# Unread matmuls ahead of waits on TensorE, in a kernel of cross-attention and a gated recurrence

## The chip, the cores and the metric

The kernel runs on one core of one Trainium2 chip. The time is the device time of one execution, in microseconds (us); of several runs the median is given. Engines are named as in the profile: PE is TensorE (PEld its weight loads), DVE is VectorE, ACT is ScalarE, POOL is GpSimd, SP is SyncE, which issues the DMAs.

## What is computed

Two layers over 8 samples of 256 tokens by 512 channels, in float32. The first is a non-local attention block without a softmax: `y = theta(x) · phi(ctx) · g(ctx) / 512`, a 1x1 convolution, a batch norm and a residual. The second is a block of the RWKV kind: a layer norm, five mixes of each token with the one before, from which decay `w`, key `k`, value `v`, receptance `r` and gate `g` are made, then a recurrence in 32 heads of size 16,

```python
def step(s, inp):
    k_l, v_l, w_l, r_l = inp
    a = k_l[..., :, None] * v_l[..., None, :]
    out = jnp.einsum('bhs,bhst->bht', r_l, faaaa * a + s)
    return (a + w_l[..., None] * s, out)
```

then a norm by head, the gate, the output product `Wo`, a residual, a second layer norm, and a feed-forward part with a key `fWk`, a receptance `fWr` and a value `fWv`:

```python
rr = sigmoid(xr2 @ fWr.T); kk = square(relu(xk2 @ fWk.T)); x = x + rr * (kk @ fWv.T)
```

## The kernel before

All is written out by hand: each engine has a `program()`, a list of calls in the order in which that engine runs them, and semaphores between the engines. No planner sets the order; PE, DVE, ACT and POOL each work their list from top to bottom, so an instruction that waits holds up all behind it on its engine. The lists interleave up to three samples: the first layer and the mixes of sample u+1 (functions `a_...`), the recurrence of sample u (`b_...`) and the output part of sample u-1 (`c_...`, the fourth stage).

The recurrence inside blocks of 16 tokens is done by levels of 1, 2, 4, 8 tokens: POOL (`b_prods`, L2524 to L2544) multiplies receptances and keys of token pairs into `prod`, PE (`b_visit`, L572) sums them by head with blocks of ones into the 2048 columns of PSUM called `CHPA` (matmul at L591, 32x32 tiles, 16 matmuls of 2 instructions each in a visit), and the DVE (`b_weigh`, L1860) multiplies these sums with the values. Five visits for each sample, v = 0 to 4; for v = 0 the products are the DVE's, for v = 1 to 4 POOL's. A visit waits for `av_ready` (L581: the DVE has read the sums of the visit before out of `CHPA`), in some visits for one more semaphore (L583), and then for `prod_pool` (L585: POOL's products). `prod` is one buffer: POOL makes the products of the next visit only when PE has summed the last ones (`chunk_mm`).

The key of the fourth stage (`c_key`, L670) is 16 matmuls of 128x128 by 128x256 into `PC`, 2 PSUM banks of 512 columns; the first tile waits for each of the four parts of `xk2_ready`. These come from the DVE (`c_shift`, L1958): it waits for `xc_ready` (ACT has read the turned tiles out of `PC` into `xc`, L1370), subtracts (L1964), and mixes (L1968). The matmul instructions are recorded at the line of a helper: L513 `columns_tile` (key, value, receptance and gate, told apart by the weights' names), L520 `rows_part`, L643 `turn_rows_half`, L661 `c_wo`, L494 the mixes. A helper `keep_warm` (L371) issues four matmuls whose result nobody reads, once, at the start.

Of the kernel before, what the change touches and what calls it, by code (L numbers as in the profile page):

```python
# [10 lines left out]
P = 128  # L11
# [10 lines left out]
def build_xattn_rwkv(nc, x_d, ctx_d, shift_d, s0_d, chan_d, bnv_d, theta_b_d, pgb_d, thetaT_d, pgT_d, ww_d,  # L22
                     maa_w1_d, maa_w2_d, dec_w1_d, low_w_d, square_d, ident_d, ones16_d, half_d, out_d):
    B, L, C = x_d.shape
# [23 lines left out]
    with ExitStack() as ctx:  # L48
        def sb(name, shape):
            return ctx.enter_context(nc.sbuf_tensor(name, shape, F32))  # L50

        def ps(name, shape):
            return ctx.enter_context(nc.psum_tensor(name, shape, F32))

        def sem(name):
            return ctx.enter_context(nc.semaphore(name))
# [13 lines left out]
        sq_w = {n: sb("sq_" + n, [P, CT, C]) for n in SQUARE}  # L70
# [62 lines left out]
        PC = ps("PC", [P, 1024])  # L133
        CH, PA = CHPA[:, 0:1024], CHPA[:, 1024:2048]
# [20 lines left out]
        def cols(t):  # L155
            return t.rearrange("p (c t) -> p c t", c=CT)
# [31 lines left out]
        y_turned, ya_ready, yg_ready, wo_mm, x2_ready, bn2_stat, bn2_aggr, rstd2_ready, z2_ready, z2_turned, xc_ready = (  # L188
            sem(n) for n in ["y_turned", "ya_ready", "yg_ready", "wo_mm", "x2_ready", "bn2_stat", "bn2_aggr",
                             "rstd2_ready", "z2_ready", "z2_turned", "xc_ready"])  # L190
# [9 lines left out]
        def ahead(s):  # L200

            return s in AHEAD

        def layer1(s):

            if ahead(s):
                return PC, sqb, first_a[:, 0:C], first_a[:, C:C + CI], first_a[:, C + CI:C + CI + L], x_a
            return PA, zbuf, theta, att, wa, x

        def kept(s):  # L210

            if ahead(s):
                return x1_ahead, 16 * (AHEAD.index(s) + 1)
            return x1_kept, 16 * (1 + sum(1 for b in range(s) if not ahead(b)))

        def weighed(u, v):

            return sum(N_WEIGHED) * u + sum(N_WEIGHED[0:v])
# [148 lines left out]
        def _(pe):  # L367
            def keep_warm(bank, n):

                for _ in range(n):  # L370
                    pe.matmul(bank[:, 0:L], dec[:, 0:P], dec[:], start=True, stop=True)  # L371

            def a_phi_g(s, half, *free):
                out, c_in = layer1(s)[0], ctx_a if ahead(s) else ctx_t
                if half:
                    pass
                elif ahead(s):
                    pe.wait_ge(ctx_ahead, 16 * (AHEAD.index(s) + 1))
                    if s > AHEAD[0]:
                        pe.wait_ge(x1_ready, TT * s)  # L380
                else:
                    if s == 0:
                        pe.wait_ge(const_set, 3)
                        keep_warm(CH, 4)
                    pe.wait_ge(ctx_in, kept(s)[1])
                    if s == 0:
                        pe.wait_ge(w_pg, 16)
                for f in free:
                    pe.wait_ge(*f)
                for m in [2 * half, 2 * half + 1]:  # L390
                    for kt in range(TT):
                        mm = pe.matmul(out[:, m * 256:(m + 1) * 256], c_in[:, kt, m * P:(m + 1) * P], pgT[:, kt, :],
                                       start=(kt == 0), stop=(kt == TT - 1))
                if half:
                    mm.then_inc(pg_mm, 1)
# [112 lines left out]
            def columns_tile(out, mt, w, rhs, signal, ready, values):  # L508

                for kt in range(CT):  # L510
                    if mt == 0:
                        pe.wait_ge(ready, values[kt])
                    mm = pe.matmul(out[:, mt * L:(mt + 1) * L], w[:, kt, mt * P:(mt + 1) * P], rhs[:, kt, :],  # L513
                                   start=(kt == 0), stop=(kt == CT - 1))
                if mt % 2:
                    mm.then_inc(signal, 1)
# [55 lines left out]
            def b_visit(u, v, *free):  # L572

                if v == 0:
                    if u == 0:
                        pe.wait_ge(w_const, 32)
                    else:
                        pe.wait_ge(yn_ready, TT * u)
                    pe.wait_ge(prod_dve, 2 * (u + 1))
                else:  # L580
                    pe.wait_ge(av_ready, weighed(u, v))  # L581
                for f in free:
                    pe.wait_ge(*f)  # L583
                if v:
                    pe.wait_ge(prod_pool, sum(N_PRODS) * u + sum(N_PRODS[0:v + 1]))  # L585
                n = [L + P, L, CHUNK, CHUNK, CHUNK][v]
                for q in range(4):
                    rows = slice(32 * q, 32 * (q + 1))
                    for ct in range(CT):
                        o = 32 * ((q + ct) % 4)  # L590
                        mm = pe.matmul(CHPA[o:o + 32, ct * CHUNK:ct * CHUNK + n], ones16[rows, rows], prod[rows, ct, 0:n],  # L591
                                       start=True, stop=True)
                        if q == 3:
                            mm.then_inc(chunk_mm, 1)
# [75 lines left out]
            def c_key(c, mt):  # L670
                if mt % 2 == 0:
                    if c == 0:
                        pe.wait_ge(w_sq["fWk"], 16)
                columns_tile(PC, mt, sq_w["fWk"], cols(sqb[:]), fk_mm, xk2_ready, [CT * c + kt + 1 for kt in range(CT)])

            def c_receptance(c, t, part):
# [23 lines left out]

            def program():
                a_phi_g(0, 0)
                a_phi_g(0, 1)
                setup(0)
                a_phi_g(1, 0)
                a_phi_g(1, 1)
                a_theta(0)
# [31 lines left out]
                a_gate(0, 0)  # L739
                a_gate(0, 1)  # L740
                b_visit(0, 0, (xa_ready, 10))
                a_gate(0, 2)
                a_gate(0, 3)
                b_visit(0, 1)
                a_theta(2)
                a_ranks(1)
                a_wa(2)
                a_x1(2)
                a_first_mixes(1, (av_ready, 6))
                a_phi_g(3, 0)  # L750
                b_visit(0, 2, (mix_scaled, 12))
                a_decay(1)
                a_phi_g(3, 1)
# [53 lines left out]
                a_key(2, 3)  # L807
                b_visit(1, 4, (mix_scaled, 26))
                c_key(0, 0)
                c_key(0, 1)  # L810
                c_key(0, 2)
                c_key(0, 3)
                b_turn_k(1)
# [1938 lines left out]
```

## Time and profile before

| | us |
|---|---|
| median of 3 runs | 855.24 (852.11 to 855.69) |
| the profiled execution, whole | 851.14 |
| span of its instructions | 849.1 |
| PE busy in the span | 765.7 (90%) |
| DVE busy | 610.2 (72%) |
| ACT busy | 369.6 (44%) |
| POOL busy | 305.6 (36%) |
| mean granted clock of TensorE | 0.954 |

The span runs from the first to the last instruction of the program; some 2 us of the profiled execution lie around it. Busy times are unions, so PE's 765.7 us hold every moment in which a matmul was under way. The granted clock is the share of 2.4 GHz that TensorE got: 1.00 or 0.50 at any moment.

### The profile page before, as it was taken

To read this page: it belongs to the slowest core of one execution; us is meant where nothing else is said; L and a number is where in the kernel's file an instruction comes from. 1 tells how busy PE (TensorE), PEld (TensorE's weight loads), DVE (VectorE), ACT (ScalarE), POOL (GpSimd) and SP (SyncE) were. 2 spreads that over 40 slices of the span, in tenths; PEclk is the share of its full clock that TensorE was granted. 3 is DMA by queue.
4 is the path that set the end of the run, shared out by engine and by line. 5 is a ranking of instruction groups with operands and counts; after the bars stand their busy time and mean duration, and the time that the engine had idled before them with its cause. 6 is when DMAs were issued, how large, how long until landed. Compare 5 with 4: busy or idle time off the path is not lost. (4 is left out here: it accounts for less than half of the span.)

```text
span 849.1 us, 17971 instructions
## 1 busy us (share of the span) xinstructions
PE 765.7 (90%) x7386; PEld 518.7 (61%) x7386; DVE 610.2 (72%) x1118; ACT 369.6 (44%) x733; POOL 305.6 (36%) x297
## 2 busy tenths in 40 slices
PE   9599999689997899998998899978899999979867
PEld 6378568447773578546874468635677558437443
DVE  2376987779658977698468874687787898797541
ACT  1222338512582348422393345633277328426711
POOL 3034742473207620374205740056411842560000
PEclk9799999779998999999999999989999999998989
DMA  9920112000001001010010000110000010010000
GB/s 302 343 100 1 51 52 76 1 1 1 27 1 51 1 10 69 1 50 2 27 51 30 22 2 26 51 50 1 1 3 2 26 51 2 2 50 2 22 30 25
DMA packets 17025, 34.23 MB, mean 40 GB/s; under 512 B 2224, under 2 KB 3888, under 8 KB 16944
## 3 DMA queue, kind: packets, MB, share of 16 engines
q1 hardware_dynamic: 14048, 31.20, 10.4%
q10 hardware_dynamic: 2896, 1.89, 0.7%
q8 instruction: 58, 0.95, 0.5%
q14 instruction: 23, 0.19, 0.1%
HBM read 24.70 MB, written 8.39 MB: 39 GB/s over the span
## 5 line engine op out<-in xcount | busy, mean ns | idle before, releaser
L2522 POOL TENSOR_TENSOR xmix<-xmix,xa 128x512 f32<-128x512 f32 x80 | 98.3, 1254 | 146.0 <-DVE xmix L1775 146.0
L2544 POOL TENSOR_TENSOR prod<-RA,K 128x512 f32<-128x512 f32 x96 | 110.3, 1179 | 28.8 <-PE CHPA L591 21.6
L1775 DVE SCALAR_TENSOR_TENSOR xmix<-CHPA,chan,sx 128x256 f32<-128x256 f32 x128 | 52.9, 475 | 45.0 <-PE PB L494 23.7
L1860 DVE TENSOR_TENSOR av<-CHPA,vT 128x512 f32<-128x512 f32 (+1 forms) x128 | 73.0, 612 | 12.7 <-PE CHPA L591 12.6
L1344 ACT ACTIVATE st<-av,half 32x512 f32<-32x512 f32 x64 | 74.3, 1162 | 16.3 <-DVE av L1902 14.9
L513 PE MATMUL PC<-sqb,sq_fWk 128*128 128x256 f32 x256 | 67.2, 421 | 9.8 <-DVE sqb L1968 9.7
L513 PEld LDWEIGHTS PC<-sqb,sq_fWk 128*128 128x128 f32 x256 | 52.8, 212 | 25.8 <-DVE sqb L1968 12.9
L513 PE MATMUL PB<-xmix,sq_Wk 128*128 128x256 f32 x256 | 64.5, 405 | 3.0 <-ACT W L1246 3.0
L661 PE MATMUL PC<-sq_Wo,y 128*128 128x512 f32 x128 | 63.7, 653 | 3.4 <-DVE y L1938 3.1
L591 PE MATMUL CHPA<-prod,ones 32*32 32x512 f32 (+2 forms) x1280 | 43.9, 578 | 22.3 <-POOL prod L2536 14.2
L513 PEld LDWEIGHTS PB<-xmix,sq_Wk 128*128 128x128 f32 x256 | 50.1, 202 | 17.8 <-ACT W L1246 5.7
L1877 DVE TENSOR_REDUCE yred<-av 128x64 f32<-128x512 f32 (+1 forms) x96 | 60.8, 673 | 0.1
L513 PE MATMUL PB<-xmix,sq_Wv 128*128 128x256 f32 x256 | 59.3, 383 | 0.0
L520 PE MATMUL PC<-sq_fWv,kk 128*128 128x512 f32 x128 | 58.4, 601 | 0.0
L520 PE MATMUL PC<-sq_fWr,sxc 128*128 128x512 f32 x128 | 58.1, 598 | 0.0
L513 PE MATMUL PB<-xmix,sq_Wg 128*128 128x256 f32 x256 | 58.1, 381 | 0.0
L513 PE MATMUL PB<-xmix,sq_Wr 128*128 128x256 f32 x256 | 57.4, 380 | 0.0
L2556 POOL TENSOR_TENSOR K<-K,W 128x512 f32<-128x512 f32 x8 | 13.7, 1707 | 117.6 <-DVE prod L1802 117.6
L513 PEld LDWEIGHTS PB<-xmix,sq_Wg 128*128 128x128 f32 x256 | 47.9, 190 | 8.6 <-issue 1.8
L513 PEld LDWEIGHTS PB<-xmix,sq_Wr 128*128 128x128 f32 x256 | 48.2, 190 | 7.6 <-issue 0.7
L513 PEld LDWEIGHTS PB<-xmix,sq_Wv 128*128 128x128 f32 x256 | 47.5, 190 | 8.3 <-issue 2.3
L661 PEld LDWEIGHTS PC<-sq_Wo,y 128*128 128x128 f32 x128 | 26.0, 210 | 38.4 <-issue 31.4
(163 smaller groups left out, 1368.6 us busy)
## 6 DMA issues: line engine op xcount, KB each, us to landing
x<-x_rows SPq DMA_DIRECT2D x11, 512.0 KB, 3.4
x<-in_x SPq DMA_DIRECT2D x8, 512.0 KB, 3.8
x_rows<-x SPq DMA_DIRECT2D x8, 512.0 KB, 3.7
out_x<-x SPq DMA_DIRECT2D x8, 512.0 KB, 2.8
ctx_t<-in_ctx SPq DMA_DIRECT2D x5, 512.0 KB, 3.7
y<-in_ctx SPq DMA_DIRECT2D x3, 512.0 KB, 8.8
sq_Wk<-in_square SPq DMA_DIRECT2D x1, 1024.0 KB, 12.8
sq_Wv<-in_square SPq DMA_DIRECT2D x1, 1024.0 KB, 15.7
```

Source lines behind the costliest of these rows:

```text
L513: mm = pe.matmul(out[:, mt * L:(mt + 1) * L], w[:, kt, mt * P:(mt + 1) * P], rhs[:, kt, :], start=(kt == 0), stop=(kt == CT - 1))
L520: mm = pe.matmul(out[:, t * C:(t + 1) * C], lhs[:, kt, t * P:(t + 1) * P], w[:, kt, :], start=(kt == 0), stop=(kt == CT - 1))
L591: mm = pe.matmul(CHPA[o:o + 32, ct * CHUNK:ct * CHUNK + n], ones16[rows, rows], prod[rows, ct, 0:n], start=True, stop=True)
L661: mm = pe.matmul(PC[:, t * C:(t + 1) * C], y[:, t * C + kt * P:t * C + (kt + 1) * P], sq_w["Wo"][:, kt, :], start=(kt == 0), stop=(kt == C ...
L1344: act.activation(st[dst:dst + 32, :, q // 2, :, lo:lo + S], blocks, ACT.Copy, scale=half[src, 0:1]).then_inc(st_ready, 1)
L1775: i = dve.scalar_tensor_tensor(xmix[:, SLOT_OF[name], ct, :], src[:, ct * L:(ct + 1) * L], vec("maa_" + name, ct), sx[:, ct, :], ALU.add, ...
L1860: dve.tensor_tensor(by_pair(dst, h), by_pair(CHPA[:, ct * CHUNK:ct * CHUNK + nb * h * h], h), value, ALU.mult).then_inc(av_ready, 1)
L1877: dve.tensor_reduce(yred[:, lo:lo + n], by_pair(av[:, ct % 2, :], h), AX.X, ALU.add).then_inc(red_ready, 1)
L2522: pool.tensor_tensor(m, m, xa[:, ct:ct + 2, 1:L + 1], ALU.add).then_inc(mix_ready, 1)
L2544: pool.tensor_tensor(by_pair(prod[:, ct, :], h), r, k, ALU.mult).then_inc(prod_pool, 1)
L2556: pool.tensor_tensor(ke, ke, wfactor(h, 1), ALU.mult).then_inc(K_up, 1)
```

## The change

A new helper issues `n` matmuls on a full 128x128 piece of the weights `Wk` (in SBUF from the start), each into the first 256 columns of a PSUM bank; no instruction reads the result, and the bank's next use begins with `start=True`, which overwrites it. In each visit with v = 1 to 4, two of them go into the first columns of `CHPA` (its first half is called `CH`), behind the waits for `av_ready` and the further semaphore, ahead of the wait for `prod_pool`. Ahead of the first tile of the fourth stage's key, four go into `PC`, behind a wait for `xc_ready` that is new on PE. In all, 8 samples x 4 visits x 2 + 8 x 4 = 96 matmuls. Nothing is removed or moved.

```diff
+            def stream_unread(bank, n):
+
+                w = sq_w["Wk"]
+                for _ in range(n):
+                    pe.matmul(bank[:, 0:L], w[:, 0, 0:P], w[:, 0, 0:L], start=True, stop=True)
+
@@ b_visit
                 for f in free:
                     pe.wait_ge(*f)
                 if v:
+                    stream_unread(CH, 2)
                     pe.wait_ge(prod_pool, sum(N_PRODS) * u + sum(N_PRODS[0:v + 1]))
@@ c_key
                 if mt % 2 == 0:
                     if c == 0:
                         pe.wait_ge(w_sq["fWk"], 16)
+                    if mt == 0:
+                        pe.wait_ge(xc_ready, 9 * (c + 1))
+                        stream_unread(PC, 4)
                 columns_tile(PC, mt, sq_w["fWk"], cols(sqb[:]), fk_mm, xk2_ready, [CT * c + kt + 1 for kt in range(CT)])
```

## Rows read from the trace of the kernel before

**Rows 1.** The page: busy time of the engines, and the clock in 40 slices

```profile
PE 765.7 (90%) x7386; PEld 518.7 (61%) x7386; DVE 610.2 (72%) x1118; ACT 369.6 (44%) x733; POOL 305.6 (36%) x297
...
PEclk9799999779998999999999999989999999998989
```

**Rows 2.** Idle time of PE ahead of L591 by what ended it: us, times

```profile
  POOL prod L2536: 14.2, 6
...
  POOL prod L2544: 1.7, 2
```

**Rows 3.** Waits of PE, the key's: us in total, times, longest

```profile
PE PC L513 <- DVE sqb L1968: 9.7, 7, 3.6
```

**Rows 4.** Groups of instructions, the receptance: busy us, mean ns of one, idle before

```profile
L513 PE MATMUL PB<-xmix,sq_Wr 128*128 128x256 f32 x256 | 57.4, 380 | 0.0
```

**Rows 5.** Line L371, the warm-up: ns min/median/max, first and last start

```profile
L371 PE MATMUL CHPA<-dec x8: 634/634/796, 1.2 to 4.4; 128*128 128x256 f32 x8
```

**Rows 6.** Timeline of PE: start, us, what, [idle before it, and who ended it]

```profile
185.35 2.02 PE L591 MATMUL CHPA<-prod,ones 32*32 32x512 f32 x32 [1.78 <-DVE av L1860]
...
368.66 1.14 PE L591 MATMUL CHPA<-prod,ones 32*32 32x512 f32 x32
370.86 1.55 PE L661 MATMUL PC<-sq_Wo,y 128*128 128x512 f32 x3 [1.06 <-DVE y L1938]
...
465.97 0.73 PE L591 MATMUL CHPA<-prod,ones 32*32 32x256 f32 x32 [2.22 <-POOL prod L2536]
...
481.61 0.72 PE L591 MATMUL CHPA<-prod,ones 32*32 32x512 f32 x16 [0.63 <-POOL prod L2544]
```

**Rows 7.** Timeline around visit 1 of sample 5

```profile
564.54 3.23 POOL L2536 TENSOR_TENSOR prod<-RA,K 128x256 f32<-128x256 f32 x4
565.58 0.68 DVE L1842 TENSOR_TENSOR yred<-CHPA,vT 128x512 f32<-128x512 f32 x1
...
567.92 1.17 PE L591 MATMUL CHPA<-prod,ones 32*32 32x256 f32 x32 [3.86 <-POOL prod L2536]
```

**Rows 8.** Timeline, the start of keys 0, 1, 2, 3, 5 and 7

```profile
201.16 2.18 PE L513 MATMUL PC<-sqb,sq_fWk 128*128 128x256 f32 x9 [1.73 <-DVE sqb L1968]
...
292.93 4.33 PE L513 MATMUL PC<-sqb,sq_fWk 128*128 128x256 f32 x11 [1.37 <-DVE sqb L1968]
...
391.33 0.70 PE L513 MATMUL PC<-sqb,sq_fWk 128*128 128x256 f32 x2 [1.57 <-DVE sqb L1968]
...
495.39 1.35 PE L513 MATMUL PC<-sqb,sq_fWk 128*128 128x256 f32 x5
...
714.36 1.99 PE L513 MATMUL PC<-sqb,sq_fWk 128*128 128x256 f32 x8 [0.52 <-DVE sqb L1968]
...
816.85 2.89 ACT L1370 ACTIVATE xc<-PC,chan 128x128 f32<-128x128 f32 x8
...
821.57 4.70 PE L513 MATMUL PC<-sqb,sq_fWk 128*128 128x256 f32 x11 [3.61 <-DVE sqb L1968]
```

**Rows 9.** Busy time by stretch, clock third from last: three of twelve, and their sum

```profile
293.30:296.70 3.40, 3.40 (x10) 2.74 (x9) 3.40 (x8) 0.00 (x0) 1.77 (x2) 0.50 0.00 0
...
566.40:573.20 6.80, 5.28 (x37) 2.16 (x38) 4.54 (x8) 0.00 (x0) 5.47 (x6) 0.50 0.07 26
...
764.30:771.20 6.90, 5.59 (x21) 4.83 (x22) 6.83 (x14) 4.82 (x11) 0.00 (x0) 0.51 0.00 1
...
sum 68.20, PE 53.34 PEld 32.74 DVE 54.03 ACT 19.37 POOL 41.54; mean PE 4.45 PEld 2.73 DVE 4.50 ACT 1.61 POOL 3.46
```

**Rows 10.** Timeline of PE, two waits for the DVE

```profile
599.58 1.23 PE L494 MATMUL CHPA<-tmix,maa_w 32*128 32x256 f32 x8 [2.63 <-DVE av L1860]
...
761.58 0.65 PE L643 MATMUL PC<-ident,sqb 128*128 128x128 f32 x4 [2.40 <-DVE sqb L1955]
```

## The prediction

> **What bounds the kernel now.** I read first the shares of the engines. TensorE (PE) is busy for 90% of the span, VectorE (DVE) for 72% [rows 1]: almost nothing can be put on PE for nothing, so the question for each unread matmul is whether PE stands still at that place. Second come PE's waits at the two places that the change fills. The visits of the sums wait for POOL's products eight times, 14.2 + 1.7 = 15.9 us together [rows 2]; there are 32 visits with a product wait in the code (8 samples, visits 1 to 4), so 24 of them never stand still for products. The first matmuls of the fourth stage's key wait for the DVE's mix, 9.7 us in seven waits [rows 3]. Third comes the granted clock: after the first stage there are twelve stretches at 0.50 (1.2 instead of 2.4 GHz), 68.2 us in sum, in which PE is busy for 53.3 us [rows 9]. At full clock that work would take half, so 26.7 us is the most that an always full clock could give back there.
>
> I write (u,v) for sample u, visit v.
>
> **Price of one unread matmul.** It is a full 128x128 by 128x256 float32 matmul, like those of the receptance: each is two instructions, and 256 of those keep PE busy for 57.4 us, 0.224 us each [rows 4]; so 0.45 us for one matmul, 0.90 us for a pair ahead of a visit, 1.79 us for four ahead of a key. At half clock it is about double: the visit at 185.35 takes 2.02 us where the one at 368.66 takes 1.14 [rows 6], and instructions of the same form in the warm-up start 0.46 us apart (seven steps in 3.2 us) [rows 5]. These are the two ends of the price; I take the lower one wherever the rows show full clock. All 96 are 64 x 0.45 + 32 x 0.45 = 43 us of new PE work. Their weight loads lie under the matmuls as the receptance's do, and cost nothing; if that cover were gone, each would show some 0.2 us.
>
> **Visits.** The pair is put behind the wait for the DVE's products of the visit before, ahead of the wait for POOL's. Twenty-four visits have no product wait, like the one at 368.66, which follows the matmul before it without idle time [rows 6]: the pair delays the visit and all that PE has queued behind it, 24 x 0.90 = 21.5 us. One of these, (1,3) at 185.35, runs at half clock [rows 6], so 0.9 more. Its 1.78 us of idle time don't help: the DVE ends that wait, and the pair is behind it. Of the eight that wait, (1,1), (2,1) and (5,1) are longest, 3.3 to 3.9 us, yet most of that is the wait for the DVE too. In (5,1) the DVE's product ends at 565.58 + 0.68 = 566.26 and POOL's at 564.54 + 3.23 = 567.77 [rows 7], which leaves 1.51 us; the clock is at half, the pair takes 1.79, and 0.28 us sticks out, three times 0.8 us. (4,1), idle for 2.22 us [rows 6], and two waits near 1 us hide their pairs. (4,3) has 0.63 us of idle time [rows 6], part of it for the DVE: between 0.27 and 0.9 us sticks out, I take 0.4, near the lower end, since both waits end close together. The last of the eight, (0,1), waits for so short a time that I price its pair in full, 0.9. Visits together: 21.5 + 0.9 + 0.8 + 0.4 + 0.9 = **24.5 us**.
>
> **Keys.** The four are released when ScalarE has read the turned tiles out of the bank, then the key waits for the DVE's mix as before. The added wait itself costs nothing: the DVE's subtraction waits for the same, and the mix comes behind it. Against 1.79 us stand these waits: key 0 has 1.73 us, key 1 1.37, key 2 1.57, key 5 0.52 [rows 8], so 0.1 + 0.4 + 0.2 + 1.3 sticks out. Keys 3, 4 and 6 start without a wait, like the one at 495.39 [rows 8]: 3 x 1.8 = 5.4 (key 6 lies in the stretch at half clock of 764.30 [rows 9], which I expect to shrink; if it stays, 1.8 more). Key 7 waits 3.61 us, but ScalarE is done only at 816.85 + 2.89 = 819.74 and the key starts at 821.57 [rows 8]; 1.83 us against four at half clock, 3.58, is 1.75 more. Keys together: **9.2 us**.
>
> **Given back by the clock.** The stretch at 293.30 begins just behind key 1's wait, and PE is busy for all of its 3.40 us [rows 9]: filled, the clock should stay up, and the work takes 1.7 us less. The same holds for those at 392.3 (key 2) and 467.4 (visit (4,1)). That at 566.40 should end one step of 3.4 us earlier, since PE no longer stands still in it; those at 600.5 and 764.30 [rows 9] follow waits of 2.63 and 2.40 us [rows 10] which shrink, below. Six times 1.7 is **10.2 us**. The others follow waits that the change doesn't fill.
>
> The row and the Trainium skill differ on how much the clock can matter. By "TensorE: Matmul & The Clock Gate" (What's actually happening), the penalty of ramps is under 1% of a typical span, which here would be, as an estimate from that page, no more than 8.5 us for all stretches; the trace's 26.7 us after the first stage is 3%, so the measurement decides. By the page the clock could never pay for 96 matmuls.
>
> **Absorbed by later waits.** A delay of PE vanishes where PE next waits for a DVE that wasn't delayed. Ahead of 370.86 PE waits 1.06 us for the DVE's gated product, ahead of 185.35 1.78 us for the DVE [rows 6]: the pairs of (3,2) and (1,2), 0.9 each, go in there. Ahead of 599.58 PE waits 2.63 us for a DVE that has its own queue of products [rows 10]: the pair of (5,3) and key 4's four, 2.6. Ahead of 761.58 it waits 2.40 us [rows 10]: the pairs of (7,3) and (7,4), 1.8. Together **6.2 us**. Most other waits of PE follow its own earlier work by way of ScalarE or the DVE, and move with it. What is late next is then the DVE's weighting of each visit, and POOL's next products, which wait for the visit to release their buffer.
>
> **Sum.** 24.5 + 9.2 = 33.7 us of delay, less 10.2 and 6.2: +17.3 us. The profiled execution took 851.14 us with a span of 849.1; its like would be 866.4 of span and 868.4 in all. The median of the runs shown, 855.24, is 4.1 us above it, so the forecast is 855.2 + 17.3 = 872.5, **872 us**, with 866 to 880 for this case alone (a few steps of 1.7 us of the clock either way).
>
> **Rivals.**
> - The clock pays for it all. If the unread matmuls keep PE at 2.4 GHz in every one of the twelve stretches, 26.7 us come back in place of 10.2: 33.7 - 26.7 - 6.2 = +0.8, 856 us, not slower. The point from which it decides: the clock's return has to pass some 23 us, so ten of the twelve stretches must go. For it: the stretches follow idle times of PE of 1.4 to 3.9 us, which is what the change fills. Against it: half of the stretches follow waits where nothing is put (the turning of tiles, the decay's second product, the mixes). Chance 0.18.
> - The DVE and ScalarE set the pace in more places than I have found, and absorb half of the delay: 16.9 - 10.2 = +6.7, 862 us. For it: the DVE's 72%, and long unbroken runs of it. Against it: PE is busy for 90% [rows 1], so it seldom waits for anyone. Chance 0.20.
> - Nothing comes back, as the clock falls at other places instead, and the waits that I count as absorbing move with PE: +33.7, 889 us. For it: each wait not filled can fall in a worse place once all moves. Against it: the waits filled stand directly ahead of the stretches. Chance 0.12.
> - The forecast: 0.50.
>
> **Numbers.** About 0.5% (4.3 us) is what a measurement of this kernel tells from no change, so faster means below 851, slower above 859.5. The first rival lies in part on either side of 851: 0.09 faster, 0.09 same. Of the second, 0.04 falls in the same band. Slower gets the rest. The range leaves out the lower half of the first rival and most of the third: 856 to 886.
>
> **What would show it.** In the changed profile a new group of 192 unread matmul instructions with some 43 us of busy time. Right: the visits' idle time for POOL falls from 15.9 us by about half, the keys' 9.7 by more than half, PE's busy share rises to 92% or so, and the DVE's waits for the visits grow. The stretches at 293 and 392 are gone and the clock's mean is a little above 0.954. Wrong: a mean clock of 0.98 or more would speak for the first rival; the added 43 us with PE's idle time down by 30 for the second; a mean clock not above before's for the third.

## The result, and the profile after

The changed kernel takes 866.56 us (median of 4 runs, 863.15 to 868.25) against 855.47 (852.11 to 857.45): ratio 1.0129, 95% interval 1.0082 to 1.0175. Timed again in more rounds (the last experiment) it is 1.0153, 1.0108 to 1.0199. So it is slower, by 11 to 13 us; 872 was forecast, 17 us more than before.

The profiled execution took 868.25 us with a span of 866.2. The page's shares and clock, against [rows 1]:

```profile
PE 804.0 (93%) x7578; PEld 552.6 (64%) x7578; DVE 607.5 (70%) x1118; ACT 369.7 (43%) x733; POOL 304.3 (35%) x297
...
PEclk9899999999998999999999999999999999998979
```

PE is busy for 38.3 us more in a span 17.1 us longer, so it stands still for 21.2 us less. The DVE's work is the same, spread over a longer span. Who ended PE's idle time ahead of the visits' matmuls (now L598), and who waited for them (source view, us and times); against [rows 2]:

```profile
its engine sat idle before it (us, times) until:
  POOL prod L2546: 0.2, 1
...
who waited for it (us, times):
  POOL prod L2554: 34.7, 13
  DVE av L1870: 25.9, 19
```

The 15.9 us of waiting for POOL have become 0.2. The time is not saved: 6.3 us of it is now idle time ahead of the unread pairs, which wait there for the DVE (`yred` in the row of `CHPA` below), and the rest is full of unread matmuls. And the visits now come late for others: in the same view of before, POOL's products waited 21.6 us for L591 and the DVE's weighting 12.6; now 34.7 and 25.9.

The unread matmuls as groups (L377) and the key behind them; columns busy us, mean ns, idle before:

```profile
L519 PE MATMUL PC<-sqb,sq_fWk 128*128 128x256 f32 x256 | 59.4, 387 | 0.0
L377 PE MATMUL CHPA<-sq_Wk 128*128 128x256 f32 x128 | 38.5, 428 | 8.1 <-DVE yred L1852 6.3 <-DVE av L1870 1.9
L377 PE MATMUL PC<-sq_Wk 128*128 128x256 f32 x64 | 18.4, 439 | 1.8 <-ACT xc L1380 1.8
```

The two groups of unread matmuls are busy for 56.9 us, where the prediction looked for some 43: a pair's busy time counts its last matmul to the end (1.03 us at 374.79 below, for a delay of 0.86), and some of them run at half clock. The key's 9.7 us of waiting [rows 3] are gone too, and its own 256 instructions take 59.4 us; before they took 67.2 (a row of the page of before), since parts of keys 1, 2 and 4 ran at half clock then (the stretches at 293, 392 and 600) and do not now. Single places, in the timeline of PE (start, us, what, idle before):

```profile
267.84 2.08 PE L377 MATMUL CHPA<-sq_Wk 128*128 128x256 f32 x4 [0.96 <-DVE yred L1852]
...
374.79 1.03 PE L377 MATMUL CHPA<-sq_Wk 128*128 128x256 f32 x4
375.75 1.14 PE L598 MATMUL CHPA<-prod,ones 32*32 32x512 f32 x32
377.04 2.41 PE L668 MATMUL PC<-sq_Wo,y 128*128 128x512 f32 x5 [0.15 <-DVE y L1948]
...
502.02 1.99 PE L377 MATMUL PC<-sq_Wk 128*128 128x256 f32 x8
503.85 4.48 PE L519 MATMUL PC<-sqb,sq_fWk 128*128 128x256 f32 x20
...
602.30 1.99 PE L377 MATMUL PC<-sq_Wk 128*128 128x256 f32 x8
...
607.68 1.13 PE L500 MATMUL CHPA<-tmix,maa_w 32*128 32x256 f32 x8
...
836.07 3.78 PE L377 MATMUL PC<-sq_Wk 128*128 128x256 f32 x8 [1.83 <-ACT xc L1380]
```

At 374.79 the pair stands ahead of visit (3,2), which waited for nobody [rows 6]: from the pair's start to the visit's it is 0.96 us. The product behind it waited 1.06 us for the DVE and now waits 0.15: 0.91 of the delay is absorbed. At 502.02 key 3's four push back a key that started without a wait [rows 8], by 1.83 us. At 602.30 key 4's do the same, but the mixes at 607.68, which had 2.63 us of idle time ahead of them [rows 10], now have none. At 267.84, visit (2,1), and at 836.07, key 7, the unread matmuls run at half clock.

The stretches at half clock after the first stage are ten with 47.9 us, where twelve had 68.2 [rows 9]. Their sum over all instructions, and then over the unread matmuls alone (windows view):

```profile
sum 47.90, PE 44.04 PEld 29.10 DVE 36.29 ACT 12.01 POOL 23.86; mean PE 4.40 PEld 2.91 DVE 3.63 ACT 1.20 POOL 2.39
...
sum 47.90, PE 15.17 PEld 10.12; mean PE 1.52 PEld 1.01
```

So 44.0 - 15.2 = 28.9 us of the kernel's own matmul time is left at half clock, of 53.3; the 24.4 us that moved to full clock give back 12.2. Of the unread ones 15.2 us run at half clock, and cost 7.6 us more than they would at full clock.

### The profile page after: what moved, and what is told of

Same layout as the page of the kernel before. It is cut to its first block, busy times and chain, and to the rows that moved or that the text cites. A ratio compares the mean times of both kernels' runs of the same rounds, so it can differ in the third digit from the quotient of the medians.

```text
span 866.2 us, 18331 instructions
## 1 busy us (share of the span) xinstructions
PE 804.0 (93%) x7578; PEld 552.6 (64%) x7578; DVE 607.5 (70%) x1118; ACT 369.7 (43%) x733; POOL 304.3 (35%) x297
## 4 chain that ended last, share of the span: by engine, by line
PE 76%; DVE 9%; issue 5%; ACT 4%; SPq 3%; DMA 2%; POOL 1%; DVEq 0%; ACTq 0%; POOLq 0%
PE PB L519 23%; PE PC L526 11%; PE PC L668 6%; PE PC L519 5%; PE CHPA L500 4%; PE CHPA L598 4%; PE CHPA L377 3%; PE CHPA L627 3%; SPq L321 3%; PE PC L377 2%; PE CHPA L643 2%; PE CHPA L464 2%; DVE xmix L1785 2%; DMA y<-in_ctx 2%; DVE av L1870 2%
## 5 line engine op out<-in xcount | busy, mean ns | idle before, releaser
L2554 POOL TENSOR_TENSOR prod<-RA,K 128x512 f32<-128x512 f32 x96 | 108.3, 1159 | 41.0 <-PE CHPA L598 34.7
L1870 DVE TENSOR_TENSOR av<-CHPA,vT 128x512 f32<-128x512 f32 (+1 forms) x128 | 73.1, 613 | 25.9 <-PE CHPA L598 25.9
L668 PE MATMUL PC<-sq_Wo,y 128*128 128x512 f32 x128 | 59.3, 615 | 2.2 <-DVE y L1948 2.2
L519 PE MATMUL PC<-sqb,sq_fWk 128*128 128x256 f32 x256 | 59.4, 387 | 0.0
L519 PEld LDWEIGHTS PC<-sqb,sq_fWk 128*128 128x128 f32 x256 | 49.2, 194 | 8.9 <-issue 2.0
L519 PEld LDWEIGHTS PB<-xmix,sq_Wg 128*128 128x128 f32 x256 | 47.9, 190 | 8.6 <-issue 1.8
L598 PE MATMUL CHPA<-prod,ones 32*32 32x512 f32 (+2 forms) x1280 | 42.6, 563 | 5.0 <-DVE xmix L1785 4.4
## 6 DMA issues: line engine op xcount, KB each, us to landing
sq_Wv<-in_square SPq DMA_DIRECT2D x1, 1024.0 KB, 16.4
```

Of the source, the lines that this page charges most:

```text
L668: mm = pe.matmul(PC[:, t * C:(t + 1) * C], y[:, t * C + kt * P:t * C + (kt + 1) * P], sq_w["Wo"][:, kt, :], start=(kt == 0), stop=(kt == C ...
L1870: dve.tensor_tensor(by_pair(dst, h), by_pair(CHPA[:, ct * CHUNK:ct * CHUNK + nb * h * h], h), value, ALU.mult).then_inc(av_ready, 1)
L2554: pool.tensor_tensor(by_pair(prod[:, ct, :], h), r, k, ALU.mult).then_inc(prod_pool, 1)
```

## The experiments

All are compared with the kernel before, in runs on the same chip. The ratio and its 95% interval stand with each; 1% is 8.5 us.

**The parts: keys alone, visits alone.** The one kernel leaves out the pairs, the other the block ahead of the key:

```diff
 # keys alone
-                    stream_unread(CH, 2)
 # visits alone
-                    if mt == 0:
-                        pe.wait_ge(xc_ready, 9 * (c + 1))
-                        stream_unread(PC, 4)
```

> Only the fours ahead of the keys. By the theory (an unread matmul costs 0.45 us where PE does not wait, nothing where it waits, and the clock comes back where a filled wait stood ahead of a stretch at half clock): 9.2 us stick out, 3.4 to 5 come back by the clock (the stretches at 293 and 392), about 2 are absorbed by the wait at 600: +2 to +4 us, ratio 1.002 to 1.005. By the rival that the clock is not moved by the filled waits: +7, 1.008. By the rival that the keys carry the loss: +9 or more.

> Only the pairs ahead of the visits. By the theory 24.5 us stick out, some 5 to 7 come back by the clock (467, the second half of 566, 600 or 764), 5 are absorbed: +9 to +15 us, ratio 1.011 to 1.018; POOL's and the DVE's waits for the visits grow as with the whole change. By the rival that the keys carry the loss: +3 or less.

Measured: keys 1.0037 (1.0018 to 1.0057), visits 1.0107 (1.0076 to 1.0138). Both are as the theory had them, the visits just under its lower end; the product, 1.0144, is the whole change. The visits carry three quarters of the loss.

The trace of the visits alone also shows what the clock owes to the fours. Its half-clock time after the first stage is 47.6 us, as little as that of the whole change; that of the keys alone is 64.7. Nothing is put ahead of keys 1 and 2 in it, and their waits stay (1.37 and 1.45 us), yet the clock is whole behind them, where it was halved before (293.30 [rows 9], and 392). The start of key 1 in its timeline, and the stretches behind keys 1 and 2 (windows view, clock third from last):

```profile
299.33 1.99 PE L519 MATMUL PC<-sqb,sq_fWk 128*128 128x256 f32 x8 [1.37 <-DVE sqb L1975]
...
292.50:305.00 12.50, 11.13 (x85) 8.29 (x84) 10.63 (x17) 3.00 (x9) 8.33 (x7) 1.00 0.00 1
395.00:410.00 15.00, 13.55 (x101) 10.57 (x100) 14.03 (x24) 3.67 (x10) 4.36 (x3) 1.00 0.01 2
```

With the keys alone these two stretches are gone as well. So filling their waits is not the only thing that removes them; what the pairs elsewhere do to them is not shown.

**Only where PE waits, and only where it doesn't.** The first has pairs in six visits and fours ahead of four keys, the second has all the others:

```diff
                 if v:
-                    stream_unread(CH, 2)
+                    if (u, v) in [(1, 1), (2, 1), (3, 1), (4, 1), (5, 1), (7, 2)]:
+                        stream_unread(CH, 2)
@@ c_key
-                    if mt == 0:
+                    if mt == 0 and c in [0, 1, 2, 7]:
```

(the second: `not in` at both places)

> Pairs in the six visits that wait longest for products ((1,1) to (5,1) and (7,2)), fours ahead of keys 0, 1, 2 and 7, none elsewhere: 28 of the 96 unread matmuls. By the theory 3 us stick out and four steps of 1.7 us of the clock come back: -2 to -5 us, ratio 0.994 to 0.998, mean clock 0.965 or more. By the rival that the clock falls elsewhere instead: +1 to +3 us at a mean clock of 0.955.

> The complement of the third experiment: pairs in the 26 other visits, fours ahead of keys 3 to 6, 68 unread matmuls. By the theory nearly all of their 30 us delays PE, 6 us are absorbed by later waits, and the clock returns 2 to 5 us only where such a delay shortens a wait: +17 to +22 us, ratio 1.020 to 1.026, which with the third's 0.9931 makes the whole change's 1.013 or somewhat over. By the rival that the kernel is set by the DVE and ScalarE: +10 or less, 1.012.

Measured: 0.9931 (0.9907 to 0.9955) and 1.0226 (1.0199 to 1.0253). This tells the matter: the same kind of instruction, put where PE waits, gains 5.9 us, and put where it does not, loses 19.2 us. Both are near what was expected, the gain a little above its range. The profile of the first, its stretches at half clock over all instructions and over the unread ones:

```profile
sum 47.60, PE 41.08 PEld 24.59 DVE 37.67 ACT 12.38 POOL 24.24; mean PE 5.14 PEld 3.07 DVE 4.71 ACT 1.55 POOL 3.03
...
sum 47.60, PE 9.28 PEld 5.40; mean PE 1.16 PEld 0.68
```

With 28 unread matmuls it has as little time at half clock as the whole change with 96: 47.6 us against 47.9, and the 68 by themselves have 65.1. The kernel's own matmul time at half clock is 41.1 - 9.3 = 31.8 us here and 28.9 in the whole change, so the other 68 bought some 1.5 us from the clock. Place by place it is less plain: with the 68, too, the waits ahead of keys 1 and 2 are unfilled (1.36 and 1.44 us) and the clock behind them is whole. The mean clock is 0.963 in the profiled execution and 0.967 in the median of the twelve runs, where 0.965 or more was expected.

**Twice as many.** Four in each visit in place of two:

> The change with four unread matmuls in each visit in place of two. By the theory the second pair finds almost no wait: 32 times 0.86 less 1 to 3 us that the longest waits still hide, and less 3 to 6 us that later waits absorb: +18 to +24 us over the change, +29 to +35 over the kernel before, ratio 1.034 to 1.041. By the rival that the DVE and ScalarE set the pace and absorb half of what is put on PE: +12 over the change, ratio 1.027. By the rival that more unread matmuls keep the clock up and pay for themselves: ratio 1.015 or less.

Measured: 1.0372 (1.0335 to 1.0408), 2.2 to 2.4% over the change, some 19 us for 64 more matmuls. That is 0.30 us for each of them net, where 0.43 is its full price; the rest is absorbed, hidden or given back by the clock, whose mean rose to 0.973 and did not pay for them.

**More of the waits.** On the kernel with 28, the visits (1,1), (2,1), (4,1) and (5,1) get more ahead of the wait for the DVE; or the last samples' output part does; or both:

```diff
                 else:
+                    if v == 1 and u in [1, 2, 4, 5]:
+                        pe.wait_ge(mix_scaled, 10 * (u + 1) + 4)
+                        stream_unread(PB[:, C:2 * C], {1: 2, 2: 4, 4: 1, 5: 4}[u])
                     pe.wait_ge(av_ready, weighed(u, v))
@@ c_wo, part 0
+                    if c == B - 1 and t == 0:
+                        stream_unread(CH, 4)
                     pe.wait_ge(yg_ready, TT * c + t + 1)
@@ c_turn
+                if c == B - 1:
+                    stream_unread(CH, 1 if t else 4)
+                elif c == B - 2:
+                    pe.wait_ge(x2_ready, TT * c + t + 1)
+                    stream_unread(PC[:, t * C:(t + 1) * C], 1 if t else 4)
                 pe.wait_ge(z2_ready, TT * c + t + 1)
@@ c_key
+                    if mt == 0 and c == B - 1:
+                        stream_unread(CH, 7)
-                    if mt == 0 and c in [0, 1, 2, 7]:
+                    if mt == 0 and c in [0, 1, 2]:
```

> The third experiment, and in visits (1,1), (2,1), (4,1) and (5,1) 2, 4, 1 and 4 more unread matmuls ahead of the wait for the DVE, in the second bank of PB once the DVE has read it. By the theory PE's idle time of 6.2 us there falls under 2, and the stretches at half clock that begin in it (257, 561) go or halve: 2 to 5 us better than the third, ratio 0.987 to 0.991. By the rival that what the third gained has nothing to do with the clock: no better than the third, 0.993 or more.

> The third experiment, and unread matmuls in the waits of the last two samples' output part: five ahead of the turning of sample 6, four ahead of the last output product, five ahead of the last turning, seven in place of four ahead of the last key. By the theory the stretches at half clock at 759 and 814 go or halve: 2 to 5 us better than the third, ratio 0.987 to 0.991. By the rival that these waits move with PE's own chain, so that each unread matmul that is not wholly inside a wait costs its time: 0 to 2 us worse than the third.

> The additions of the two runs before together, on the third. By the theory their gains add: 4 to 9 us better than the third, ratio 0.983 to 0.988, mean clock 0.975 or more. By the rival that the clock falls elsewhere instead: no better than the better of the two.

Measured: ahead of the DVE's wait 1.0090 (1.0069 to 1.0110), the tail 0.9904 (0.9883 to 0.9924), both 1.0021 (1.0005 to 1.0036). The tail gains 2.3 us over the kernel with 28, at the lower end of what was expected, and the intervals of the two just overlap; its waits for the DVE's second norm are 2.1 us in sum, where before they were 6.6. The other is a miss: 11 added matmuls cost 13.6 us, where the theory looked for a gain and the rival for no gain. With both, the gains do not add either. The trace of the former says where. The waits of PE that nothing in the profile ends ("issue"), in the waits view of that kernel, and one of them in its timeline; then the same place in the kernel with 28, where a stop of 1.1 us falls just behind the run:

```profile
PE CHPA L631 <- issue: 6.8, 3, 3.4
PE PC L519 <- issue: 2.1, 1, 2.1
...
319.48 0.26 PE L631 MATMUL CHPA<-vz,prod 32*32 32x32 f32 x2 [3.42 <-issue]
319.67 2.08 PE L519 MATMUL PB<-xmix,sq_Wv 128*128 128x256 f32 x4
```

```profile
316.95 0.38 PE L409 MATMUL CHPA<-zbuf 128*128 128x128 f32 x2
318.45 0.83 PE L409 MATMUL CHPA<-zbuf 128*128 128x128 f32 x6 [1.11 <-issue]
```

PE stops at the very end of a run of small matmuls of the sums over blocks (L620 before, 128 matmuls and 128 weight loads for half a sample). Counted in the order of PE's instructions, weight loads, matmuls and recorded waits together, the stops lie at numbers 5569, 11201, 12993 and 14529, and in other kernels at 3777, 7361 and 9409: each is 193 more than a multiple of 256. The page of the profile lists 58 transfers of instructions with 0.95 MB on one queue before and 60 with 0.98 after, 16.4 KB each. The traces also hold when each of these transfers landed: one of 16384 bytes for each 256 instructions of PE. In all fourteen traces PE has 23 such stops of 0.3 us or more; every one lies at such a number, and PE goes on 1.25 to 1.6 us after a transfer of this queue has landed (in the combined kernel these land at 315.68, 618.92 and 704.93, and PE goes on at 317.02, 620.27 and 706.36). So PE stops where the next piece of its program has not arrived. That fits what the Trainium skill says in "Runtime: NRT & Kernel Launch" (Terms, and What's in a NEFF): instructions of 64 bytes, refilled in blocks of 16 KiB, which makes 256 to a block. A run of 256 instructions in 1.5 us that begins just behind such a place uses up a whole block in that time. Before and the kernels so far with the change, ten in all, ordered by how many instructions behind a place of 256 the second half of a sample's sums begins:

| begins behind the place by | what it took, us (sample, kernel) |
|---|---|
| 0 to 9 | 5.10 (sample 2, ahead of the DVE's wait, and both), 5.15 (2, the 68 where nothing waits), 2.36 (1, the change); 1.48 (7, ahead of the DVE's wait: its stop of 2.1 us falls just behind the run) |
| 13 to 29 | 2.51 (4, the change), 2.19 (2, visits alone), 2.53 (3, before), 3.51 and 3.19 (5 and 6, ahead of the DVE's wait), 3.78 and 3.47 (the same, both); 1.48 (7, both) |
| 54 to 249 | 1.48 to 1.69, all 67 others |

The place alone is not enough: the run of 20 behind (7, both) shows no stop, and the first half of a sample's sums, as long and as fast, begins 3, 20 and 25 places behind in three cases of these ten kernels (sample 7 with both, sample 2 of the change, sample 4 before) and never stops. What else sets the moment at which the transfer comes stays open.

Added matmuls move all that stands behind them in PE's program, four places each. That this cost the 13.6 us was only read from a trace here, so it was tried by itself.

**The position alone.** Six matmuls of 32x32 by 32, 24 instructions, are put into PE's wait for a DMA at 35 us of the kernel with 28; the combined kernel gets 49 of them, and the tail's 54:

```diff
                 elif ahead(s):
+                    if s == 2:
+                        pe.wait_ge(x1_ready, TT * s)
+                        for _ in range(6):
+                            pe.matmul(PC[0:32, 0:32], ident[0:32, 0:32], ident[0:32, 0:32], start=True, stop=True)
                     pe.wait_ge(ctx_ahead, 16 * (AHEAD.index(s) + 1))
```

> The third experiment with six tiny unread matmuls (32x32 by 32, 24 instructions) in PE's idle time of 5.5 us at 35 us, where it waits for a DMA; all PE instructions behind them lie 24 places later in the program, nothing else changes. The runs before showed PE stopping at every place where its instruction's number is 193 more than a multiple of 256 when a run of 128 small matmuls of the sums (256 instructions in 1.5 us) begins 0 to 30 instructions behind such a place. By the theory of the code's position the second half of the sums of samples 2, 5 and 6 fall on such places (4, 6 and 4 behind): +5 to +9 us against the third, ratio 0.999 to 1.004. By the rival that the sixth experiment lost its time by its added matmuls or its added wait themselves: 0.993 as the third.

> The eighth experiment with 49 such tiny matmuls at the same place (196 instructions), by which no half of the sums begins 0 to 50 behind a place of 256. By the theory the stops of 2 to 4 us at 317, 620 and 706 go: 7 to 12 us better than the eighth, ratio 0.982 to 0.990, and 1 to 5 us better than the eleventh. By the rival that the matmuls ahead of the wait for the DVE cost their time: 0.995 or more.

> The seventh experiment with 54 tiny matmuls at that place (216 instructions). The seventh has stops of about 1 us each at 318, 471 and 618. By the theory of the code's position these go: 1 to 3 us better than the seventh, ratio 0.986 to 0.990. By the rival that the position only matters by chance: within 0.988 to 0.993.

Measured: 1.0052 (1.0029 to 1.0074), 0.9854 (0.9828 to 0.9880) and 0.9873 (0.9851 to 0.9894). Moved by 24 places, with no more work than 6 tiny matmuls in an idle time, the kernel with 28 loses 10 us and all that it had gained; moved by 196, the combined kernel gains 14. The sums over blocks as a group (busy, mean ns, idle before) with 28, moved by 24, and then the combined kernel moved by 196:

```profile
L628 PE MATMUL CHPA<-vz,prod 32*32 32x64 f32 (+1 forms) x2048 | 27.3, 215 | 1.9 <-DVE av L1906 1.4 <-ACT vz L1329 0.4
```

```profile
L632 PE MATMUL CHPA<-vz,prod 32*32 32x64 f32 (+1 forms) x2048 | 28.0, 215 | 8.3 <-issue 6.4 <-DVE av L1910 1.5 <-ACT vz L1333 0.4
```

```profile
L635 PE MATMUL CHPA<-vz,prod 32*32 32x64 f32 (+1 forms) x2048 | 27.5, 215 | 2.6 <-DVE av L1922 1.4 <-ACT vz L1345 0.7 <-issue 0.3
```

The stops in the moved kernel are 6.4 us; it lost more than that, and the clock accounts for it: stretches at half clock begin at 317.6, 621.4 and 706.7, directly at the stops, and the time at half clock, without the last moments, goes from 47.6 to 61.2 us. The expected loss of 5 to 9 us left that out.

The combined kernel loses 6.6 us of stops by being moved (7.4 to 0.8), and its time at half clock falls from 37.4 to 13.6 us; 10.2 us of these 23.8 were stretches that began at the stops, and why the others went is not shown. For the tail the move decides little: 0.9873 lies where the theory had it, but its interval overlaps that of the tail unmoved. Of the three places named in what was expected there, 471 was no stop but a wait for ACT (1.00 us).

The combined kernel, moved, is the fastest of all: 839.22 us against 851.91 of the kernel before on that chip. Its clock is 0.984, and after the first stage's end at 153 us it has four stretches at half clock until the last matmuls:

```profile
sum 13.60, PE 13.21 PEld 9.97 DVE 11.59 ACT 3.58 POOL 12.23; mean PE 3.30 PEld 2.49 DVE 2.90 ACT 0.90 POOL 3.06
```

Against the tail alone, moved, its 1.6 us are within the intervals: whether the matmuls ahead of the DVE's wait gain anything stays open, though they cost nothing once the program lies well. The kernel before has a stop of its own (0.9 us) and was not moved by itself, so up to about 1 us of what the moved kernels gain over it can be that stop.

**The change again**, unaltered:

> The change as it is, timed again in more rounds, to size it. By the runs of its parts (keys 1.0037, visits 1.0107; places that wait 0.9931, places that don't 1.0226): 1.0144 to 1.0156 if they add, +12 to +13 us. By the sum of the prediction, 17.3 us, 1.020.

Measured: 1.0153 (1.0108 to 1.0199), which agrees with the sum of the parts. The prediction's 1.020 is at its upper edge.

## Why the prediction was right, and where it was off

**Which unread matmuls cost.** Right, and it is the heart of the matter: the prediction counted the visits that never stand still for products, and priced their pairs in full. The 68 matmuls at such places cost 19.2 us by themselves, the 28 at waits gain 5.9. By the prediction's own terms the first should have cost 30.4 less 6.2 absorbed and a third of what the clock gives, 20.8, and the second gained 3.5 (3.3 sticking out, four steps of 1.7 us back); the gain was larger than its terms.

**What sticks out.** Right to half a microsecond. Laid side by side matmul for matmul, the two traces give each place's own delay, that is by how much a visit or key comes later against the matmul ahead of it: 24.6 us for the 32 visits (forecast 24.5) and 9.6 for the eight keys (9.2). In part errors cancel. A pair costs 0.86 us in the plain cases (visits at 377.93 and 666.00 before), where 0.90 was forecast, but 1.0 to 1.1 in some others and 1.5 ahead of (4,4), which the prediction did not see at half clock; (4,3) costs 0.88 in place of 0.4, and (0,1) 0.6 in place of 0.9. Key 6 stayed at half clock and costs 2.6.

**The clock.** The size was right in the profiled execution: 20.3 us less at half clock, where six steps of 3.4 us were forecast. The stretches at 293, 392, 467 and 600 and the second half of that at 566 went as said; but those at 293 and 392 went with the keys alone and also in two kernels that leave these waits unfilled, so that it takes the filled wait to keep the clock up there is not shown. The one at 764.30 did not go: PE's wait ahead of it shrank from 2.40 us to 1.29 only. That at 491 doubled, and new ones began at 286 and 821. Against that, the longest, 160 to 174, shrank to 3.4 us, which wasn't foreseen. That 15.2 us of the unread matmuls themselves run at half clock was foreseen in part only. The estimate of no more than 8.5 us that the prediction drew from the Trainium skill's "TensorE: Matmul & The Clock Gate" (What's actually happening) took a figure given for the ramp at a kernel's start as one for all later stretches; in the traces 12.2 us came back, and 14.5 us were still lost.

**Absorbed.** Shown for (3,2) (0.91 of the 0.9 forecast) and for the wait at 599.58 (all of its 2.63). At 761.58 it was 1.1 in place of 1.8, and for (1,2) 0.3 in place of 0.9: the wait of 1.78 us at 185.35 is still 1.44, since the DVE came later with the visit. Together 5.0 in place of 6.2.

**The sum.** The forecast holds, but its size is off, and the term that was mis-sized is what comes back. The sum of +17.3 fits the two profiled executions, 849.1 and 866.2, by 0.2 us, while the timed runs give 11 to 13 us. With 34.2 us sticking out, 21 to 23 came back in the timed runs, where the prediction has 10.2 + 6.2 = 16.4. By the parts it is the visits: the keys gave back 9.6 - 3.2 = 6.4 us, about as expected, and the visits 24.5 - 9.1 = 15.4, where the second expectation has 10 to 12. In the trace of the visits alone the kernel's own matmul time at half clock falls from 53.3 to 31.2 us, which gives back 11 us by itself; 5 to 7 were expected.

That the profiled pair agrees with the sum is partly luck. The execution profiled of before was faster than all the timed runs beside it, and that of the changed kernel the slowest of its own four; single executions of the kernel before differ by 8.6 us on one chip (848.29 us at a mean clock of 0.960, 856.92 at 0.948). The changed kernel's profile is also 1.4 us later before the first unread matmul is reached, at 84 us of the kernel before, and it has 0.6 us more of the stops below.

**The rivals.** That the clock pays for all is refuted in both directions: at places without a wait it returned nothing that paid, and doubling the dose cost 19 us more. That half is absorbed is refuted by the doubled dose: 0.30 of 0.43 us came through. That nothing comes back is refuted by the kernel with 28.

**Not in the prediction** was that added instructions move the rest of PE's program. In the change itself this is small: two stops of 0.7 and 0.9 us at the sums, against one of 0.9 before. In the run of the 68 it is 3.4 us, so 2.5 of the 19.2.

## What to carry to other kernels

Put unread matmuls only where the trace shows the engine waiting behind the grant of the bank, and no more than the wait holds; count place by place, since a wait in the code is not a wait on the chip (here 8 of 32). Before a change that adds or takes away PE instructions is judged, look for "issue" stops in runs of small matmuls: the same edit was worth +0.2% or -1.5% by where the program's blocks of 256 fell. And of kernels whose single executions scatter by 1%, a sum made on one profiled execution carries that scatter into the forecast.

## What the runs showed that was not expected

- PE stops for 0.5 to 3.4 us where a block of 256 of its instructions ends inside or just behind a run of 256 small ones, if the run is the second half of a sample's sums and begins 0 to 29 instructions behind the block's start (12 cases of 13 in ten kernels; the first half never stopped). PE goes on 1.25 to 1.6 us after a transfer of its program has landed. Filling instructions in an idle time move the stops away (0.9854 against 1.0021).
- The clock falls at the longer of these stops: in the kernel moved by 24 places a stretch at half clock begins at each of its three, of 1.4 to 3.1 us.
- Before, the granted clock fell behind an idle time of 1.4 us (key 1, at 293.30), and in two other kernels it did not fall behind the same one; 28 matmuls in the right waits returned as much clock time as 96, and 68 elsewhere hardly any.
